# Sorting two key lists one after the other instead of together, and moving row scatters between stages

### Which function is being tuned?

```python
# layer 0: only the first n edges are read
tmp = einsum('nh,nhd->nd', alpha[:n], xt[col[:n]])
# layer 1: attention over incoming edges, edge attribute of width 256
e = (edge_attr @ We).reshape(-1, H, C)
alpha = sum(q[dst] * (k[src] + e), -1) / sqrt(C)        # softmax by dst
out = segment_sum((v[src] + e) * alpha, dst) + x @ Ws + bs
# layer 2: edge attribute of width 20, summed by source
msg = x[col] * (silu(rbf @ Wf1 + bf1) @ Wf2 + bf2)
agg = segment_sum(msg, row)
# layer 3: attention over incoming edges again, by dst
```

### What does the change do?

`place_stage` sorts the target list first and the source list after it. The targets are counted alone; then, group by group, they are ranked while the sources are counted four groups behind; then the sources are ranked. The first row of each key and group comes from one scan instead of 51 chained additions. Half of the comparisons are marked by VectorE and half by ScalarE, for both lists. A `RowScatter` can now cover a part of a list, and the last six source items are a scatter of their own, `src_first`.

| stage | items before | items after |
|---|---|---|
| place | 17 dst | 30 dst |
| norm n0 | 1 dst | 1 dst |
| first graph stage (`l0_gnn_stage`) | 6 dst | 0 |
| norm n1, `l0_ffn_stage` | 1 and 20 dst | 1 and 20 dst |
| norm n2, projection | 1 and 6 dst | 1 and 5 src |
| loop of `attend1_stage` | 26 src | 26 src |
| merge m1, norm n3 | 2 and 2 src | 1 and 1 src |
| expert stage (`l1_ffn_stage`) | 20 src | 17 src |
| norm n4 | 2 src | 1 src |

```diff
@@
-        self.items, self.done, self.looped, self.rounds, self.odd = ETILES // self.TILES_AN_ITEM, 0, 0, 0, False
+        self.items, self.done, self.looped, self.rounds, self.odd = last, first, first, 0, False
+        self.joined_in_loop = 0
...
+                def count_group(s, g):
+
+                    h = s * G + g
+                    if h >= 2:
+                        pe.wait_ge(kept, h - 1)
+                    if g % 2 == 0:
+                        c = g // 2
+                        pe.wait_ge(bits_made, s * 2 + c // UNITS + 1)
+                        to = ps[:, HIST[h % 2], 2 * P:4 * P].bitcast(BF16)
+                        for j in range(4):
+                            nc.tensor.transpose(to[:, j * P:(j + 1) * P], bits[:, :, :, c % UNITS, j].rearrange("p u b -> p (u b)"), ident[:])
+                    pe.wait_ge(lo_made, h + 1)
+                    pe.wait_ge(hi_made, h + 1)
+                    for m in range(8):
+                        last = nc.tensor.matmul(ps[:, HIST[h % 2], m * W:HB].rearrange("p (n a) -> p n a", a=W), lo_hot[:, h % 2, m, :],
+                                                hi_hot[:, h % 2, m, :].unsqueeze(1).broadcast_to([P, 8 - m, W]),
+                                                start=(m == 0), stop=(m == 7), skip_group_check=True)
+                    last.then_inc(counted, 1)
...
+                def look(s, g, k):
+                    h = s * G + g
+                    if k == 0 and h >= 2:
+                        pe.wait_ge(taken, h - 1)
+                    pe.wait_ge(turned, h * 2 + k + 1)
                     for j in range(4):
+                        t = k * 4 + j
+                        what = ([counts[s][:, g, t - 1, :]] if t else []) + [begin_hi[:, g], begin_lo[:, g]]
+                        for i, v in enumerate(what):
+                            last = nc.tensor.matmul(ps[:, SEL[h % 2], t * W:(t + 1) * W], lot[:, h % 2 * 2 + k, j * P:(j + 1) * P], v,
+                                                    start=(i == 0), stop=(i == len(what) - 1))
+                    if k == 1:
+                        last.then_inc(looked, 1)
...
+                    pe.wait_ge(marked_dve, h + 1)
+                    pe.wait_ge(marked_act, h + 1)
+                    for t in range(4):
+                        nc.tensor.matmul(at[:, t:t + 1], after[:, h % 2 * 2, t * P:(t + 1) * P], ones[:], start=True, stop=True)
+                    for t in range(4):
+                        nc.tensor.matmul(at[:, 4 + t:5 + t], ones_row[:], middle[:, t:t + 1], start=True, stop=False)
+                        last = nc.tensor.matmul(at[:, 4 + t:5 + t], after[:, h % 2 * 2 + 1, t * P:(t + 1) * P], halves[:], start=False, stop=True)
+                    last.then_inc(ranked, 1)
+
+                def find_base(s):
+                    pe.wait_ge(summed, s + 1)
+                    nc.tensor.matmul(ps[:, SEL[0], MID:MID + W], core.c("lt"), count[:, s], start=True, stop=True)
+                    nc.tensor.matmul(ps[:, SEL[0], MID + W:MID + 2 * W], core.c("ones"), count[:, s], start=True, stop=True).then_inc(based, 1)
+                    pe.wait_ge(begun, s + 1)
+
+                for g in range(G):
+                    count_group(0, g)
+                for s in range(2):
+                    for g in range(G + (BEHIND if s == 0 else 1)):
+                        if g == 1:
+                            find_base(s)
+                        for k in range(2):
+                            if g < G:
+                                spread_lo(s, g, k)
+                            if 1 <= g <= G:
+                                look(s, g - 1, k)
                         if 1 <= g <= G:
+                            rank(s, g - 1)
                         if g < G:
+                            for u in range(2):
+                                compare(s, g, u)
+                        if s == 0 and g >= BEHIND:
+                            count_group(1, g - BEHIND)
...
+                def find_begins(s):
+                    dve.wait_ge(kept, (s + 1) * G)
+                    totals = counts[s][:, :, 7, :].rearrange("p g a -> p a g")
+                    ch.link(nc.vector.tensor_reduce(count[:, s], totals, AX, ALU.add))
+                    dve.sem_inc(summed, 1)
+                    ch.add(nc.vector.tensor_copy(added[:, :, 1:G], totals[:, :, 0:G - 1]))
+                    dve.wait_ge(based, s + 1)
+                    ch.link(nc.vector.tensor_copy(total, ps[:, SEL[0], MID + W:MID + 2 * W]))
+                    ch.link(nc.vector.tensor_tensor_scan(run, total, total, 0.0, ALU.add, ALU.max))
+                    ch.link(nc.vector.tensor_tensor(run, run, total, ALU.subtract))
+                    ch.link(nc.vector.tensor_tensor(base[:, s], ps[:, SEL[0], MID:MID + W], run, ALU.add))
+                    ch.link(nc.vector.tensor_copy(added[:, :, 0], base[:, s]))
+                    flat = lambda v: v.rearrange("p a g -> p (a g)")
+                    ch.link(nc.vector.tensor_tensor_scan(flat(begin), flat(inside[:]), flat(added), 0.0, ALU.mult, ALU.add))
+                    whole = begin.rearrange("p a g -> p g a")
+                    ch.link(nc.vector.tensor_copy(begin_hi[:], whole))
+                    ch.link(nc.vector.tensor_tensor(begin_lo, whole, begin_hi[:], ALU.subtract))
+                    dve.sem_inc(begun, 1)
+
+                def mark(s, g):
+                    h = s * G + g
+                    dve.wait_ge(compared, h * 2 + 1)
+                    if h >= 2:
+                        dve.wait_ge(ranked, h - 1)
+                    nc.vector.tensor_scalar(after[:, h % 2 * 2, :], ps[:, Z[0], :], core.c("cut"), None, ALU.is_gt).then_inc(marked_dve, 1)
+
+                def take(s, g):
+                    h = s * G + g
+                    dve.wait_ge(looked, h + 1)
+                    dve.wait_ge(ranked, h + 1)
+                    ch.settle()
+                    ch.link(nc.vector.tensor_tensor(picked, ps[:, SEL[h % 2], 0:HB].rearrange("p (t a) -> p t a", a=W), hit[:, h % 2], ALU.mult))
+                    ch.link(nc.vector.tensor_reduce(before, picked, AX, ALU.add))
+                    ch.link(nc.vector.tensor_tensor(place[:, s, g * 8:g * 8 + 8], ps[:, SEL[h % 2], RANK], before, ALU.add))
+                    dve.sem_inc(taken, 1)
+                    dve.sem_inc(placed, 1)
+
                 for g in range(G):
+                    make_hot(0, g)
                 for s in range(2):
+                    find_begins(s)
+                    for g in range(G + (BEHIND if s == 0 else 1)):
+                        if g < G:
+                            mark(s, g)
+                        if 1 <= g <= G:
+                            take(s, g - 1)
+                        if g < G:
+                            h = s * G + g
+                            ch.add(nc.vector.tensor_tensor(hit[:, h % 2], core.c("iota25").unsqueeze(1).broadcast_to([P, 8, W]),
+                                                           split[:, 1, s, g * 8:g * 8 + 8].unsqueeze(2).broadcast_to([P, 8, W]), ALU.is_equal))
+                        if s == 0 and g >= BEHIND:
+                            make_hot(1, g - BEHIND)
...
-        src_rows = RowScatter(core, ctx, "src", 2, by_src, a["edge_attr_20"], keys_f[:, ::-1], place[:, 1])
+        EARLY = ETILES // 8 - 6
+        src_rows = RowScatter(core, ctx, "src", 2, by_src, a["edge_attr_20"], keys_f[:, ::-1], place[:, 1], 0, EARLY)
+        src_first = RowScatter(core, ctx, "src_first", 2, by_src, a["edge_attr_20"], keys_f[:, ::-1], place[:, 1], EARLY, ETILES // 8)
...
-                place_stage(core, a["x"], a["consts"], (a["dst"], a["src"]), base, count, place, keys_f, ends, dst_rows.share(17), packing)
+                place_stage(core, a["x"], a["consts"], (a["dst"], a["src"]), base, count, place, keys_f, ends, dst_rows.share(30), packing)
-                        l0_gnn_stage(core, xt, early, normed_table, dst_rows.share(6), base, count, ends, windows, local_rows)
+                        l0_gnn_stage(core, xt, early, normed_table, dst_rows.share(0), base, count, ends, windows, local_rows)
+                        src_first.open(core, weights, "src_first_row")
-                        norm_stage(core, "n2", xt, dst_rows.share(1), early)
+                        norm_stage(core, "n2", xt, src_first.share(1), early)
-                        project_stage(core, xt, early, q_table, kv_table, dst_rows.share(99), windows)
+                        project_stage(core, xt, early, q_table, kv_table, src_first.share(99), dst_rows.share(99), windows)
-            merge_stage(core, "m1", 0, base, count, partial, by_dst, finals, SEG, HEADS, inv, share=src_rows.share(2))
+            merge_stage(core, "m1", 0, base, count, partial, by_dst, finals, SEG, HEADS, inv, share=src_rows.share(1))
-                    norm_stage(core, "n3", xt, src_rows.share(2), early)
+                    norm_stage(core, "n3", xt, src_rows.share(1), early)
```

(172 more changed lines are left out.)

87 lines of the change are left out of this document (30 added, 57 removed).

### Where does the old version spend its time?

One profiled execution on the slowest core, in us unless ns is written; L12 is line 12 of the kernel. 1 busy time (PEld: TensorE's weight loads), 2 busy tenths in 40 slices (PEclk: granted clock), 3 DMA queues, 4 the chain that ended last, 5 costly groups with the idle time before them and its releaser, 6 DMA issues. The chain is left out here.

```text
span 5935.4 us, 75040 instructions
## 1 busy us (share of the span) xinstructions
PE 3924.8 (66%) x20734; PEld 3086.6 (52%) x20786; DVE 2880.9 (49%) x5971; ACT 1662.2 (28%) x3754; POOL 2398.5 (40%) x2542
## 2 busy tenths in 40 slices
PE   7537141786788888832506787775899946666458
PEld 6425140565666666622405666664677735555345
DVE  8527331624677777742115565553333354444463
ACT  5325020220222222210204454442333312222223
POOL 0260637125555556535465444442000045565400
PEclk6557565897999999965758788787899967677769
DMA  4151435125888989832425555552100025555510
GB/s 64 53 167 48 149 99 189 47 77 180 253 267 269 268 265 268 256 98 68 121 59 149 152 158 165 154 147 85 51 0 0 0 85 160 156 165 158 155 37 22
DMA packets 651743, 780.67 MB, mean 132 GB/s; under 512 B 151299, under 2 KB 574067, under 8 KB 647828
## 3 DMA queue, kind: packets, MB, share of 16 engines
q1 hardware_dynamic: 363278, 294.11, 18.0%
q0 software_dynamic: 117920, 308.04, 17.4%
q10 hardware_dynamic: 170374, 176.38, 9.8%
HBM read 510.46 MB, written 272.14 MB: 132 GB/s over the span
## 5 line engine op out<-in xcount | busy, mean ns | idle before, releaser
L1450 POOL DMA_INDIRECT by_dst<-dst_row,place x416 | 406.2, 976 | 609.8 <-POOLq L148 287.4
L2613 POOL DMA_INDIRECT fl_far<-x_table,fl_index x416 | 426.4, 1025 | 469.4 <-DVEq L2807 347.5
L2024 POOL DMA_INDIRECT a_far<-kv_table,a_index x416 | 426.9, 1026 | 381.5 <-DVE a_index L2186 271.9
L2650 PE MATMUL ps<-fl_w,fl_hid 128*128 128x256 f32 x1664 | 462.7, 427 | 131.6 <-issue 60.8
L2345 POOL DMA_INDIRECT a_far<-src_table,a_index x416 | 415.0, 998 | 297.8 <-issue 273.8
L2650 PEld LDWEIGHTS ps<-fl_w,fl_hid 128*128 128x128 f32 x1664 | 345.3, 214 | 200.3 <-issue 103.6
L2058 PE MATMUL ps<-a_w,a_edge_t 128*128 128x256 f32 x1664 | 414.6, 394 | 0.0
L2194 DVE TENSOR_TENSOR a_far<-ps,a_far 128x1024 f32<-128x1024 f32 x208 | 254.0, 1221 | 277.8 <-remote 180.7
L2399 PE MATMUL ps<-a_msg,a_same 128*128 128x264 f32 x832 | 298.0, 512 | 123.0 <-ACT a_msg L2428 107.1
L2058 PEld LDWEIGHTS ps<-a_w,a_edge_t 128*128 128x128 f32 x1664 | 316.6, 201 | 37.5
L3424 POOL DMA_INDIRECT starts<-p_near,p_at x25 | 24.3, 973 | 716.1 <-DMA starts<-p_zero 701.0
(11 more groups left out here) (559 smaller groups left out, 9304.1 us busy)
## 6 DMA issues: line engine op xcount, KB each, us to landing
partial<-a_out ACTq DMA_DIRECT2D x208, 546.0 KB
a_edge<-by_dst SPq DMA_DIRECT2D x104, 516.0 KB
partial_f<-fl_out ACTq DMA_DIRECT2D x26, 2056.0 KB
dst_row<-in_edge_attr SPq DMA_DIRECT2D x52, 1024.0 KB
xn_sb<-q_table SPq DMA_DIRECT2D x416, 128.0 KB
fl_keys<-key_rows SPq DMA_DIRECT2D x26, 1024.0 KB
a_keys<-local_rows SPq DMA_DIRECT2D x104, 128.0 KB
m_far<-kv_table SPq DMA_DIRECT2D x15, 640.0 KB, 6.2
```

The costliest lines, as they stand in the source:

```text
L1450: self.nc.gpsimd.indirect_dma_start(out=self.table, out_offset=bass.IndirectOffsetOnAxis(ap=self.place[:, n:n + 1], axis=0), in_=self.row[ ...
L2024: gathered[b % 4].count(nc.gpsimd.indirect_dma_start(out=far[:, b, u, :], out_offset=None, in_=kv_table, in_offset=bass.IndirectOffsetOnAx ...
L2613: gathered[q * 4 + t // 4].count(nc.gpsimd.indirect_dma_start(out=far[:, q, t, :], out_offset=None, in_=table, in_offset=bass.IndirectOffs ...
L2650: last = nc.tensor.matmul(ps[:, FILT[v], u % 2 * D:(u % 2 + 1) * D], hid[:, qb % 2, k, u * P:(u + 1) * P], w2_sb[:, k, :], start=False, st ...
```

### What were the times without the change?

| what | value |
|---|---|
| median of 3 runs | 5922.05 us (5913.92 to 5947.45) |
| the profiled execution's own time | 5937.21 us |
| its span | 5935.4 us |
| mean granted TensorE clock (share of full speed) | 0.776 |
| PE busy | 3924.8 us (66%) |
| DVE (VectorE) busy | 2880.9 us (49%) |
| POOL (GpSimd) busy | 2398.5 us (40%) |
| ACT (ScalarE) busy | 1662.2 us (28%) |
| scatters into `by_dst`, line 1450 | 416, 976 ns each |
| scatters into `by_src`, line 1450 | 208, 977 ns each |
| scatters into `by_src` in the loop, line 1479 | 208, 1023 ns each |

### Did it help?

The edit cost 1.8% of the run time.

The changed kernel takes 6042.05 us (median of 10 runs, 6026.22 to 6061.47) against 5936.31 us of the kernel before, timed beside it. The ratio is 1.0182, with a 95% interval of 1.0162 to 1.0201: 1.8% slower. The profiled execution has a span of 6027.6 us against 5935.4, that is 92.2 us more.

The account below looks back on a forecast made before the run. The prediction took scatters beside unrolled work to bound the items in the sorting stage. That stage pays 95 us, later stages give back 120, a net 25 us off 5922; it predicted 5895 us, range 5825 to 5970.

Parts of the forecast that it names:

- The give-back: Stages carrying fewer items: first graph stage 55 us, expert stage 32, merge 10, two norms 15, projection 8; together 120.
- The price of the sorting stage: Sorting stage: it ends near 690 us instead of 595, so it pays 95 us.
- the price of the target rounds left after the scatters: Sorting stage: the 25 target groups left once the items are out take 3.9 us each, 98 us.
- The price of the items: Sorting stage: 30 items, each beside one target and one source-counting group, 55 matmuls instead of 66, near 11 us: 330 us.
- The price of a source round: Sorting stage: the 52 source groups take 2.4 us each, 125 us.
- the start and the two prefix steps: Sorting stage: start-up and the two prefix steps take 35 us.
- VectorE's chain of small steps not halving: Sorting stage, strongest way to the other side: source groups 3.7 us, items 12.8; kernel near 6020 us; slower by over 0.5%: 0.21.
- the sum: Whole kernel: 95 us paid in the sorting stage against 120 given back later, net 25 us off 5922.

### Why was the prediction wrong?

The prediction was 5895 us, faster; the kernel is 1.8% slower. Its frame held: scatters crawl beside unrolled work, the sorting stage would pay for the move, and later stages would give time back. The give-back was forecast at 120 us and came to 136 between the sorting stage and the filter stage: 65 in the first graph stage (forecast 55), 60 from the merge to the filter stage (57), 11 in between (8). The price of the sorting stage was forecast at 95 us and was 264.

The main cause: **in the new sorting loop TensorE and VectorE take turns, because each round's counting on TensorE needs one-hot tables (which mark the key of each edge) that VectorE builds last in the same round.** A round is the work on one group of eight tiles. A target round without scatters, which ranks a group of targets and counts a group of sources, takes 7.8 us while TensorE is busy 25 and VectorE 22 of 50 us; each of the two waits about 4 us a round for the other. With only the tables moved to the start of VectorE's round, such rounds took 4.1 us, the first gather behind the sorting stage came 100.6 us earlier, and the kernel took 1.0026 (0.9952 to 1.0100) of the kernel before instead of 1.0182.

- **The step that failed first: the price of the target rounds left after the scatters**, put at 3.9 us each and 98 us in all, without a working; a round of the old loop took 3.7. They took 177 us. Work was counted, and the order of the work in each queue was not. In the old loop counting stood in a pass of its own; in the new one it sits at the end of TensorE's round, behind a wait for the same round of VectorE. The diff shows it: the same index on both sides of the wait, and both at the end. The Trainium skill, "TensorE: Matmul & The Clock Gate", section "Step-by-step: what each phase is for", says that weight loads may be pulled ahead but matmuls stay in program order. The trace agrees: in the hole of 3.3 us before the counting no matmul of the next round starts, though its first ones need nothing from that table.
- **The price of the items**, put at 11 us each and 330 us, was 13.0 us and 390. The old loop had shown 12.8 us a group, and this was marked down because a round has fewer matmuls; that step was wrong. In the trace 57.5 of the 390 us are GpSimd's waits for places that the rounds had not yet delivered. With the tables moved alone these waits were 48.9 us and an item took 12.4 us; with the constant of the next point changed too, 5.7 us and 11.9. Without its 57.5 us the 390 would be 332, near the forecast price. What slows the rounds beside them is open.
- **The price of a source round**, put at 2.4 us by the number of matmuls, was mis-sized: 3.2 us. Each round adds a constant with four matmuls of one row that alternate with matmuls of 128 rows, and each of the eight steps costs 0.115 us instead of 0.03. With the constant summed over 128 rows the round took 2.5 us and the sorting stage ended 55.3 us earlier. The Trainium skill, "TensorEngine Tiling (Array Packing)", section "Key Properties", says that a change of tiling mode drains the engine; the times agree with that, if one row counts as another mode than 128, which no run showed by anything but the time.
- **The sizes**: of the 169 us by which the sorting stage passed its price, 79 are the target rounds, 60 the items and some 40 the source rounds; the start and the two prefix steps came out some 10 us under.
- **That the moved items themselves were the loss** is ruled out: the old sorting code with the items moved as in the change took 1.0020 (0.9954 to 1.0086) of the kernel before. The new sorting code with the items left where they were took 1.0331 (1.0272 to 1.0390).
- The way in which the prediction could have been wrong was given as VectorE's chain of small steps not halving, with 6020 us. The time was near, the reason was not: VectorE was idle for half of a target round, waiting for its turn.

With both edits, the tables first and the constant over 128 rows, the first gather came at 727.0 us, 103 us later than before, where 95 were forecast. When the filter stage began this kernel was 30.1 us ahead, where 25 were forecast for the whole. It took 0.9899 (0.9839 to 0.9958) of the kernel before, some 60 us less; by the traces about half of that lies in code behind the filter stage's start that no edit touched, and is not shown to be the change's. So the sum describes about the kernel that the change would be without these two losses.

### What carries over to other kernels?

When a loop is built from parts that ran in separate passes, draw for each wait which round of the other engine it names. Where a producer comes last in its round, its consumer blocks an in-order queue in the same round, and the producer's next round needs what stands behind that consumer, two engines take turns; the tables had two buffers here, and it did not help. The sign in a profile is two engines, each about half busy, each waiting for the other once per round. Moving the producer to the start of its round was a matter of two lines here and worth 100 us. And count small matmuls by kind, not by number: a matmul in a row that alternates between one and 128 rows took as long here as four that all had 128.

### What did the runs show of the hardware that was not expected?

- **Changing the number of rows.** Matmuls of one column that alternate between one and 128 rows start 0.115 us apart; all with 128 rows, 0.027 us.
- **The clock did not matter in the source rounds.** In the changed kernel they ran at a granted clock of 1.00 (2.4 GHz) and made 707 matmuls in 50 us; with the tables made first the granted clock there was 0.50 (1.2 GHz) and they made 709. With the constant over 128 rows they made 916 at 1.00, and with both edits 923 at 0.50.
- **Beside scatters the rounds slow down, and not evenly.** In the old sort, in the new one and with the tables made first, a round beside an item takes 12 to 13 us. In the changed kernel TensorE's waits there go to the one-hot table as well, 196.7 us in 25 rounds between 150 and 480 us. With the tables made first these waits are gone and waits put down to TensorE's own issue stand in their place, and the round is only 0.6 us shorter. With both edits the ranking got ahead of the scatters and then almost stood still, in the windows of that kernel (stretch, length, busy us and number of instructions of PE, PEld, DVE, ACT and POOL, granted clock, DMA share, GB/s):

```profile
100.00:200.00 100.00, 54.81 (x909) 41.67 (x925) 68.08 (x148) 42.53 (x75) 63.29 (x57) 0.93 0.36 118
300.00:400.00 100.00, 7.56 (x34) 3.62 (x35) 3.33 (x7) 0.69 (x1) 75.03 (x84) 0.50 0.63 197
```

TensorE makes 909 matmuls in the 100 us from 100 us on, and 34 in the 100 us from 300 us on, while POOL is busy 75.03. TensorE's waits with the tables made first, between 150 and 480 us:

```profile
PE ps L1650 <- issue: 58.1, 75, 3.3
PE ps L1662 <- issue: 48.1, 40, 2.6
PE ps L1627 <- issue: 43.9, 39, 2.6
```

No run here took the supply of instructions apart from the scatters' DMA, so the mechanism stays open.
